# FRFT and 5x5 convolution on one core: the last batch's convolution split into even and odd columns

**Trace summary.** How to read it: one execution, slowest core, us unless ns; L and a number is a source line. 1 busy time by engine, 2 the same in 40 slices (tenths; PEclk the granted TensorE clock), 3 DMA queues, 4 the chain that set the end, 5 groups by cost and what they waited for, 6 DMA issues and landing times.

```text
span 1801.4 us, 24942 instructions
## 1 busy us (share of the span) xinstructions
PE 1677.2 (93%) x8296; PEld 855.2 (47%) x8296; DVE 1323.8 (73%) x1807; ACT 1300.1 (72%) x1800; POOL 1305.7 (72%) x1116
## 2 busy tenths in 40 slices
PE   2989999988997799999999999999999999999998
PEld 1334444444454455555555555555555544444443
DVE  7687778889998999777789999778689744443111
ACT  1488888887888899777778998777778962224443
POOL 1477777777778998778777888878878884336563
PEclk8899999999998899999999999999999999999999
DMA  4122222278864246677743346777633369973432
GB/s 139 38 71 101 87 94 99 87 262 287 275 221 136 96 140 228 240 250 269 259 136 123 123 150 231 263 249 258 234 102 100 109 215 352 328 241 111 126 121 78
DMA packets 225487, 316.55 MB, mean 176 GB/s; under 512 B 17776, under 2 KB 159312, under 8 KB 225360
## 3 DMA queue, kind: packets, MB, share of 16 engines
q1 hardware_dynamic: 225360, 314.96, 51.7%
HBM read 179.77 MB, written 134.74 MB: 175 GB/s over the span
## 4 chain that ended last, share of the span: by engine, by line
PE 68%; DVE 14%; ACT 9%; issue 6%; POOL 2%; DMA 0%; ACTq 0%; SPq 0%
PE psum L1011 31%; PE psum L956 12%; PE psum L967 12%; PE psum L990 11%; ACT L508 3%; ACT Z L483 2%; DVE trf L747 2%; DVE pol L770 2%; DVE bst L581 1%; PE psum L978 1%; DVE Z L741 1%; ACT pol L508 1%; ACT sq L497 1%; ACT trf L509 1%; DVE sq L759 1%
## 5 line engine op out<-in xcount | busy, mean ns | idle before, releaser
L1011 PE MATMUL psum<-conv_in,convw 128*128 128x512 f16 x2880 | 641.6, 379 | 4.5 <-POOL conv_in L366 3.1
L1011 PEld LDWEIGHTS psum<-conv_in,convw 128*128 128x128 f16 x2880 | 277.7, 97 | 361.9 <-issue 35.3
L967 PE MATMUL psum<-Grow,split 128*128 128x512 f16 x1536 | 367.4, 391 | 53.0 <-DVE Z L741 45.9
L366 POOL TENSOR_TENSOR conv_in<-x1t,conv_in 128x520 f16<-128x520 f32 x192 | 249.1, 1325 | 79.7 <-ACT conv_in L521 79.7
L990 PE MATMUL psum<-Gcol,Z 128*128 128x254 f16 (+1 forms) x2208 | 277.6, 273 | 0.9 <-issue 0.9
L528 ACT ACTIVATE Gfull<-psum,gn 128x512 f32<-128x512 f32 x128 | 99.1, 774 | 242.4 <-PE psum L1011 177.6
L386 POOL TENSOR_TENSOR sq<-sq,pol 128x512 f32<-128x512 f32 x128 | 172.1, 1344 | 140.1 <-ACT sq L504 140.0
L967 PEld LDWEIGHTS psum<-Grow,split 128*128 128x128 f16 x1536 | 151.0, 101 | 247.3 <-issue 83.9
L956 PE MATMUL psum<-arena,mixw 128*128 128x512 f32 x512 | 240.4, 597 | 16.6 <-issue 15.8
L741 DVE TENSOR_TENSOR Z<-psum,Z 128x1024 f16<-128x1024 f32 x128 | 156.1, 1219 | 124.0 <-ACT Z L483 123.9
L990 PEld LDWEIGHTS psum<-Gcol,Z 128*128 128x128 f16 x2208 | 215.3, 98 | 64.4 <-issue 30.2
(11 more groups left out here) (159 smaller groups left out, 2458.3 us busy)
## 6 DMA issues: line engine op xcount, KB each, us to landing
pol_dram<-pol SPq DMA_DIRECT2D x128, 512.0 KB, 2.9
arena<-pol_dram SPq DMA_DIRECT2D x128, 512.0 KB, 5.5
x1t<-x_dram SPq DMA_DIRECT2D x64, 640.0 KB, 4.8
raw<-x SPq DMA_DIRECT2D x64, 512.0 KB, 4.3
arena<-x SPq DMA_DIRECT2D x128, 256.0 KB, 5.3
x_dram<-arena SPq DMA_DIRECT2D x256, 128.0 KB, 2.9
out<-Gfull SPq DMA_DIRECT2D x256, 128.0 KB, 2.2
Zmid<-Z SPq DMA_DIRECT2D x184, 2.0 KB
```

The source lines that it names most:

```text
L366: ins = G.tensor_tensor(conv_in[:, k % 2, 1, rows], x1t[:, k % 2, rows], conv_in[:, k % 2, 0, rows], ALU.subtract)
L967: ins = T.matmul(psum[:, f, :], split[:, k, xt, f, c, kb, :], Grow[:, gt, kb].rearrange("p i r -> p (i r)"), start=(kb, xt, gt) == terms[0 ...
L1011: ins = T.matmul(psum[:, 5 + n, :], convw[:, b % 2, wt, (0, 2, 1)[n], kx, :], conv_in[:, k % 2, xt, blocks, 4 - kx:4 - kx + W], start=(kx, ...
```

**Starting point.**

| what | before |
|---|---|
| device time, median of 3 (lowest to highest) | 1801.83 us (1801.65 to 1802.28) |
| the profiled execution: its time, its span | 1803.16 us, 1801.4 us |
| TensorE (PE) busy | 1677.2 us, 93% |
| VectorE (DVE) busy | 1323.8 us, 73% |
| ScalarE (ACT) busy | 1300.1 us, 72% |
| GpSimd (POOL) busy | 1305.7 us, 72% |
| 1660 to 1700 us: PE, DVE, ACT, POOL busy | 40.00, 7.53, 18.06, 24.43 us |
| granted clock of TensorE, mean | 0.98 |

**Reference program.**

```python
x = x + L0(gn(x))      # einsum('oc,bchw->bohw', w, concat[abs(Y), angle(Y)/pi]), Y = frft2d(gn(x))
x = x + L1(gn(x))      # 5x5 convolution, 32 -> 32 channels, reflect padding of 2
```

**Change tried.** Chunks 48 to 63 are computed in another way. ScalarE normalises a chunk into two half-width images, one of the even and one of the odd columns, in one of three buffers that lie in tiles no longer used. VectorE makes the differences of even and odd columns, and then the differences of blocks over all three images. A row of outputs then needs, for each of the three products, three groups of matmuls on 256 columns: three taps on the column differences, two on the shifted ones, and three on the plain columns with sums of taps. A chunk has 3 x (9 + 6 + 9) = 72 matmuls of 256 columns. GpSimd makes the low parts and the tap sums, VectorE splits the tap sums into high and low parts, for the last two batches; the outputs are put together by one VectorE operation for the shared sums and two for each half. Loads, normalisation and differences of a chunk run two steps of n further ahead, except for chunk 48. In the last batch the weights are made between the differences of chunk 48 and those of chunk 49.

```diff
+    FAST = 48
+    HW, FW = WP // 2, 3 * (WP // 2) - 1
+    PITCH = FW + HW
...
+        def fast_at(n, ago):
+
+            ks = [(chunk_at(n, ago - late), late > 0) for late in (2, 0)]
+            return [k for k, late in ks if k is not None and k >= FAST and (k % NCHUNK == 0) == late]
+
...
+        raw_flat = raw[:, :, :, :, :].rearrange("p s c k w -> p (s c k w)")
+        fastx = [raw_flat[:, at:at + 6 * PITCH].rearrange("p (k n) -> p k n", k=6) for at in (2 * NB * W, 2 * NB * W + 6 * PITCH - HW)]
+        fastx.append(trf[:, :, :, :, :].rearrange("p s j i w -> p (s j i w)")[:, 0:6 * PITCH].rearrange("p (k n) -> p k n", k=6))
...
+        def tap_sums(b):
+            home = raw[:, 1].rearrange("p c k w -> p (c k w)") if b == B - 2 else sq[:, 1].rearrange("p i j w -> p (i j w)")
+            return home[:, 0:6 * P].rearrange("p (r s n) -> p r s n", r=3, s=2)
+
+        def conv_sums(b):
+            home = raw[:, 0].rearrange("p c k w -> p (c k w)") if b == B - 2 else sq[:, 0].rearrange("p i j w -> p (i j w)")
+            return home.bitcast(F16)[:, 0:12 * P]\
+                .rearrange("p (t r s n) -> p t r s n", t=2, r=3, s=2)
 
...
-                wait(sp, "xc_lo", k - 1)
+                if k - 2 >= FAST:
+                    sp.wait_ge(S["xc_n"], k - 1)
+                else:
+                    wait(sp, "xc_lo", k - 1)
...
+                for k in fast_at(n, 6):
+                    load_chunk(k)
...
+            def fast_lo(k):
+                pool.wait_ge(S["xc_hi"], k + 1)
+                for i in range(3):
+                    rows = slice(2 * i, 2 * i + 2)
+                    ins = G.tensor_tensor(conv_in[:, k % 2, 1, rows], fastx[(k - FAST) % 3][:, rows, 0:WP], conv_in[:, k % 2, 0, rows], ALU.subtract)
+                ins.then_inc(S["xc_lo"], 1)
+                pool.wait_ge(S["fx_hi"], k - FAST + 1)
+                for i in range(2):
+                    rows = slice(3 * i, 3 * i + 3)
+                    ins = G.tensor_tensor(fast_odd[:, k % 2, 1, rows], fastx[(k - FAST) % 3][:, rows, WP:FW], fast_odd[:, k % 2, 0, rows], ALU.subtract)
+                ins.then_inc(S["fx_lo"], 1)
+
+            def sum_taps(b):
+                pool.wait_ge(S["ws_raw"], b - (B - 3))
+                G.tensor_tensor(tap_sums(b), convw_raw[:, :, 2:KT:2, :], convw_raw[:, :, 1:KT:2, :], ALU.add).then_inc(S["ws_sum"], 1)
+
...
+            def normalise_fast(k):
+                b, buf, f = k // NCHUNK, x1t[:, k % 2, 0:CB], fastx[(k - FAST) % 3][:, 0:CB]
+                bias, scale = gn2[:, b % 2, 12:13], gn2[:, b % 2, 11:12]
+                act.wait_ge(S[f"xc_in{k % 2}"], loads(k, 2))
+                act.wait_ge(S["gn2_done"], b + 1)
+                act.wait_ge(S["fold_done"], NPAIRS - WIDE // 2)
+                act.wait_ge(S["ws_ready"], 1)
+                wait(act, "ang_done", NCH if k >= FAST + 2 else 0)
+                wait(act, "fx_lo", k - FAST - 2)
+                A.activation(f[:, :, 0:W // 2], buf[:, :, 1:1 + W:2], ACT.Identity, bias=bias, scale=scale)
+                A.activation(f[:, :, FW + 1:FW + 1 + W // 2], buf[:, :, 2:2 + W:2], ACT.Identity, bias=bias, scale=scale)
+                A.activation(f[:, :, HW - 2:HW], buf[:, :, W - 1:2:4 - W], ACT.Identity, bias=bias, scale=scale)
+                A.activation(f[:, :, FW:PITCH:HW - 1], buf[:, :, 2:W - 1:W - 4], ACT.Identity, bias=bias, scale=scale)\
+                    .then_inc(S["xc_n"], 1)
+
+            def fast_hi(k):
+                act.wait_ge(S["fx_dif"], k - FAST + 1)
+                act.wait_ge(S["s1_mm"], NCH)
+                act.wait_ge(S["cv_mm"], 3 * k - 3)
+                A.copy(conv_in[:, k % 2, 0], fastx[(k - FAST) % 3][:, :, 0:WP]).then_inc(S["xc_hi"], 1)
+                A.copy(fast_odd[:, k % 2, 0], fastx[(k - FAST) % 3][:, :, WP:FW]).then_inc(S["fx_hi"], 1)
+
+            def shared_out(k):
+                b = k // NCHUNK
+                act.wait_ge(S["cv_mm"], 3 * k + 1)
+                wait(act, "cv_free", 2 * k - 2)
+                A.activation(shared[:, k % 2], psum[:, 6, :], ACT.Identity, bias=gn2[:, b % 2, 8:9], scale=gn2[:, b % 2, 9:10])\
+                    .then_inc(S["fx_mid"], 1)
 
...
+            def fast_columns(k):
+                f, n = fastx[(k - FAST) % 3], k - FAST + 1
+                odd_columns, even = f[:, 0:CB, 0:HW], f[:, 0:CB, FW:PITCH]
+                dve.wait_ge(S["xc_n"], k + 1)
+                V.tensor_tensor(f[:, 0:CB, HW:WP], even, odd_columns, ALU.subtract)
+                V.tensor_tensor(f[:, 0:CB, WP:FW], even[:, :, 1:HW], odd_columns[:, :, 0:HW - 1], ALU.subtract).then_inc(S["fx_col"], 1)
+                dve.wait_ge(S["fx_col"], n)
+                V.tensor_tensor(f[:, 5, 0:FW], f[:, 2, 0:FW], f[:, 3, 0:FW], ALU.subtract).then_inc(S["fx_extra"], 1)
+                V.tensor_tensor(f[:, 0, 0:FW], f[:, 0, 0:FW], f[:, 1, 0:FW], ALU.subtract)
+                dve.wait_ge(S["fx_extra"], n)
+                V.tensor_tensor(f[:, 2:5:2, 0:FW], f[:, 2:5:2, 0:FW], f[:, 1:4:2, 0:FW], ALU.subtract).then_inc(S["fx_dif"], 1)
+
+            def fast_shared(k):
+                b, n = k // NCHUNK, k - FAST + 1
+                dve.wait_ge(S["fx_mid"], n)
+                both = shared[:, k % 2].rearrange("p (c n) -> p c n", c=2)
+                V.scalar_tensor_tensor(both, psum[:, 1:2, 0:W].to_broadcast([P, 2, W]), gn2[:, b % 2, 9:10], both,
+                                       ALU.mult, ALU.add).then_inc(S["fx_both"], 1)
+
+            def fast_rows(k, h):
+                b, n = k // NCHUNK, k - FAST + 1
+                dve.wait_ge(S["cv_mm"], 3 * k + 2 + h)
+                dve.wait_ge(S["fx_both"], n)
+                dve.wait_ge(S[f"cv_out{h}"], 32 * k)
+                to = outs[:, h].rearrange("p j (i c) -> p c j i", c=2)
+                own = psum[:, 5 + 2 * h, :].rearrange("p (c j i) -> p c j i", c=2, j=2)
+                half = psum[:, 2 + h:3 + h, 0:W].rearrange("p o (j i) -> p o j i", j=2).to_broadcast([P, 2, 2, W // 2])
+                V.scalar_tensor_tensor(to, own, gn2[:, b % 2, 9:10], shared[:, k % 2].rearrange("p (c j i) -> p c j i", c=2, j=2),
+                                       ALU.mult, ALU.add).then_inc(S["fx_side"], 1)
+                dve.wait_ge(S["fx_side"], 2 * n - 1 + h)
+                V.scalar_tensor_tensor(to, half, gn2[:, b % 2, 9:10], to, ALU.mult, ALU.add).then_inc(S["cv_free"], 1)
+
+            def sum_homes(b):
+                dve.wait_ge(S["fold_done"], NPAIRS - 4 - WIDE // 2)
+                wait(dve, "ang_done", NCH if b == B - 1 else 0)
+
+            def sum_weights(b):
+                g, to = gn2[:, b % 2], conv_sums(b)
+                dve.wait_ge(S["ws_sum"], b - (B - 3))
+                V.tensor_scalar(to[:, 0], tap_sums(b), g[:, 14:15], None, ALU.mult).then_inc(S["ws_hi"], 1)
+                dve.wait_ge(S["ws_hi"], b - (B - 3))
+                V.scalar_tensor_tensor(to[:, 1], tap_sums(b), g[:, 14:15], to[:, 0], ALU.mult, ALU.subtract).then_inc(S["ws_ready"], 1)
+
...
                 V.tensor_scalar(g[:, 9:10], g[:, 13:14], 1.0 / (W_SCALE * X_SCALE), None, ALU.mult).then_inc(S["link2"], 1)
...
+                if b >= B - 2:
+                    sum_homes(b)
+                ins = V.tensor_scalar(g[:, 14:15], g[:, 14:15], W_SCALE, None, ALU.mult)
+                link2(ins, b, 13)
+                if b >= B - 2:
+                    V.tensor_copy(g[:, 6:7], g[:, 14:15]).then_inc(S["ws_raw"], 1)
...
                 if chunk_at(n, -2) is not None:
-                    add_middle(chunk_at(n, -2))
+                    if chunk_at(n, -2) >= FAST:
+                        fast_rows(chunk_at(n, -2), 1)
+                    else:
+                        add_middle(chunk_at(n, -2))
+                for k in fast_at(n, 4)[:1]:
+                    fast_columns(k)
+                if stat2_at(n, 3) == B - 1:
+                    factor2(B - 1)
+                    weights(B - 1)
+                    sum_weights(B - 1)
+                for k in fast_at(n, 4)[1:]:
+                    fast_columns(k)
...
+                if (chunk_at(n, -1) or 0) >= FAST:
+                    fast_shared(chunk_at(n, -1))
+                if (chunk_at(n, -1) or 0) >= FAST:
+                    fast_rows(chunk_at(n, -1), 0)
...
+            def fast_part(k, j):
+                b, f = k // NCHUNK, k - FAST
+                if f == 0 and j == 0:
+                    pe.wait_ge(S["z_lo"], NCH)
+                    pe.wait_ge(S["y_free"], NCH)
+                parts = [(n, c) for n in (1, 0, 2) for c in (0, 2, 1)]
+                for n, c in parts[:4] if j == 0 else parts[4:]:
+                    if n == 1:
+                        pe.wait_ge(S["cv_free"], 2 * k) if f == 0 else pe.wait_ge(S["fx_mid"], f)
+                        wait(pe, "fx_both", f)
+                    else:
+                        pe.wait_ge(S["cv_part"], 2 * FAST)
+                        pe.wait_ge(S["cv_free"], 2 * k - 1 + n // 2)
+                    if c == 2:
```

(63 more changed lines are left out.)

**Forecast.** The prediction took TensorE to bound the last batch before, and VectorE taking turns with GpSimd to set the cycle after. A seam of 11 us less 7 us gained made about 4 us slower: 1806 us, range 1788 to 1816.

**Effect.** Slower: a run takes 0.82% more time than it did.

The kernel got slower: 1816.72 us, the median of four runs (1815.51 to 1817.43), against 1801.74 us before; the ratio is 1.0082 with a 95% interval of 1.0069 to 1.0094. The profiled execution took 1817.43 us with a span of 1815.6 us.

The account below looks back on a forecast made before the run.

Parts of the forecast that it names:

- TensorE takes 7.9 us for a chunk of 72 short matmuls: Last batch's split chunks: 256-column matmuls take about 110 ns each, 7.9 us a chunk against 9.76 us before.
- VectorE and GpSimd take turns on operations with two SBUF sources, and a cycle takes 9.5 us: Split chunks: column differences and low parts, taking turns, need 8.9 us; VectorE's cycle is 9 to 10.3 us, taken as 9.5.
- The steady cycles give 7 us back: Last batch: 14 cycles with columns at 9.5 us and the last two at 8 gain 3.6 + 3.5 = 7 us.
- The seam costs 11 us: Before chunk 48: its columns, weights, tap sums and split, chunk 49's columns and its load on the store queue cost 11 us.
- Nothing else is lost: Whole kernel: the net of about 4 us slower counts only the 11 us cost and 7 us gain in the last batch.
- The side: Whole kernel: slower than before, by about 4 us; chances slower 0.47, faster 0.33, within 0.2% 0.2.
- The strongest way to a faster kernel: Last batch: with little waiting a cycle takes 8.3 us, the start costs 6 us, time 1785 us; chance of faster 0.33.

**Why the prediction was wrong.**

The main cause of the slowdown is the seam, the place where the last plain chunk ends and the first split chunk begins. From the last statistics sum on TensorE to the first matmul of the last batch's first chunk it takes 31.9 us in place of 15.0 us. In VectorE's order the column and block differences of two split chunks, the weights and the split of the tap sums all stand ahead of the sum of the last plain chunk, and TensorE's next chunk needs the PSUM bank that this sum frees. TensorE waited 13.5 us for it. With nothing changed but that the second split chunk was loaded, normalised and differenced two steps later, the distance fell to 21.6 us and the time from 1816.72 to 1805.83 us. By the traces 5.6 of these 10.3 us were that chunk's differences on VectorE. The other 4.7 us go to its early load and normalisation: the load held output stores in SyncE's queue, ScalarE waited 7.3 us for such stores, and VectorE's differences of the first split chunk began 11.6 us after the statistics sum in place of 6.9. No run changed one of the two alone.

Point by point:

- *TensorE takes 7.9 us for a chunk of 72 short matmuls.* Right: with the wait of a cycle taken off it is 8.1 us, and the last two chunks, which hold no column work, start 7.93 us apart. The end of TensorE's work before was read 0.3 us too late (1796.9 us for 1796.57), and the start of the last batch's first chunk 0.2 us (1640.6 for 1640.36); neither matters to the outcome.
- *VectorE and GpSimd take turns on operations with two SBUF sources, and a cycle takes 9.5 us.* Right: 9.45 us for twelve cycles in a row. With GpSimd's low parts cut to four columns the five column operations went from 6.1 to 3.8 us, TensorE was busy without a gap, and the kernel took 1791.35 us. The Trainium skill, "GPSIMD Engine Reference", section "Key points", names this contention for VectorE instructions with two SBUF inputs, and the trace agrees: operations that read PSUM for one source kept 0.74 to 0.75 us in both kernels.
- *The steady cycles give 7 us back.* The sum came out, 6.9 us from the first matmul of the first split chunk to the end, but partly by luck. The first split chunk took 10.55 us; about 2.4 us of it are the low clock of the next item, and without them it would have taken some 8.1 us (an estimate), not the 9.5 us that it was given.
- *The seam costs 11 us.* This step failed by size: 16.9 us. The order of work and the late load were named, but the 11 us were not added up from them, and the sum of the last plain chunk, which is queued behind all of it on VectorE, was not named. Read from VectorE's timelines the terms are 4.7 us of later start, 3.4 us of differences of the first split chunk, 3.2 us for the split of the tap sums and 5.6 us of differences of the second. Nor was the clock reckoned with: after its 13.5 us without work TensorE ran at a granted clock of 0.50, its 1.2 GHz level, and its first 24 matmuls took 5.07 us where 24 take 2.6 us in the steady cycle. That is part of the time after the start, so that the 6.9 us are what is left after it.
- *Nothing else is lost.* This step failed: the sum held no term for the tap sums of the batch before, which the diff makes too and no chunk reads. They put 3.4 us of work on VectorE while channels are still transformed, and TensorE's wait behind it grew from 4.0 to 7.9 us. With these sums alone left out, the step over that place went back from 19.05 to 15.19 us and the kernel took 1809.94 us.

The forecast was 11 us of seam less 7 us of gain, 4 us slower; measured are 3.9 + 16.9 - 6.9 = 13.9 us by the marks in the traces and 15.0 us by the medians. The side was right and the size was not; the range ended at 1816 us.

The strongest way to a faster kernel was named as columns and low parts that interleave with little waiting. The run with short low parts shows what that could be worth at most: 21.0 us from the first split chunk on. The kernel after has none of it: its five column operations took 6.1 us where 3.8 us were possible.

Left open is how much of the remaining 6.6 us at the seam would go if the sum of the last plain chunk stood ahead of the weights on VectorE; that order was not tried.

**What to carry to other kernels.**

When work moves from one engine to another to relieve the bound, price the engine's cycle with what it shares with its neighbour, and then walk its queue at the place where old and new code meet: what the bound engine needs there may stand behind everything that was moved ahead. Walk the queue of loads and stores there as well: one load moved ahead held up stores that another engine waited for, 7.3 us here. A short stage pays its seam in full and its gain only by the chunk, here 16.9 us against 0.31 us a cycle. Ask of each new operation who reads its result; one without a reader can still cost what it takes.

**What the runs showed of the hardware that was not expected.**

- Where both queues hold such work, VectorE and GpSimd alternate operation by operation: a column operation of 645 elements took 1.77 us with GpSimd's low parts beside it and 0.83 us with the low parts cut to four columns. The operation ahead of it, of 650 elements, lost almost nothing (0.88 against 0.83 us), and the GpSimd operation that started next to it took 1.74 us where those ahead of it took 1.15. The Trainium skill, "Trainium Architecture — The Big Picture", section "What this means for kernel authors", calls the shared port pair an exclusive lock; the waits of about one GpSimd operation agree.
- The length of TensorE's wait did not settle how long its start was slow. After 13.5 us without work the first 24 matmuls of the first split chunk took 5.07 us, and after 6.4 us, with the second split chunk prepared later, again 5.07 us, at a granted clock of 0.50. With the tap sums of the batch before left out as well, they took 4.04 us after the same 6.4 us, and in the run with those sums alone left out 4.17 us after 12.1 us.
- ScalarE took 0.97 us to normalise 640 elements read at a stride of two, where 1,280 in a row took 1.45 us before, and about 0.40 us for each of the two copies of 10 elements at the edges; side by side they make about 2.7 us a chunk. It had the time, as it was busy for 45.9 of 80 us.
